# Layer-0 expert stages of a macaron transformer: row normalisation moved from VectorE to ScalarE, transposed a block later, and routing tables in PSUM

## The chip, the cores and the metric

One core of a Trainium2 chip runs the whole program. The metric is device time in microseconds (us) of one execution, as the median of several runs. PE is TensorE, DVE is VectorE, ACT is ScalarE, POOL is GpSimd, SP issues DMAs.

## The reference, cut to what matters

The input is 16 x 256 tokens of width 128 in fp32. Three layer-0 sublayers (experts, attention, experts) are followed by three of layer 1. The change touches the two layer-0 expert sublayers alone:

```
def _layernorm(x, axis=-1, eps=1e-05):
    m = jnp.mean(x, axis=axis, keepdims=True)
    v = jnp.var(x, axis=axis, keepdims=True)
    return (x - m) / jnp.sqrt(v + eps)
...
        shared = jax.nn.silu(x @ shared_w_gate.T) * (x @ shared_w_up.T) @ shared_w_down.T
        shared = shared * jax.nn.sigmoid(x @ shared_gate_w.T)
        logits = x @ gate_w.T
        probs = jax.nn.softmax(logits.astype(jnp.float32), axis=-1)
        rw, sel = jax.lax.top_k(probs, TOP_K)
...
        gu = jnp.einsum('nd,edf->nef', x, w_gate_up)
        g, h = jnp.split(gu, 2, axis=-1)
        h = jax.nn.silu(g) * h
        expert_out = jnp.einsum('nef,efd,ne->nd', h, w_down, combine)
...
    x = x + 0.5 * _L0_ffn_ref(_layernorm(x, axis=-1), ...)
```

All 16 experts are computed for every token, and the top-2 weights (zero elsewhere) scale their outputs.

## The kernel before

The code is written engine by engine, with an instruction order set by hand and semaphores between engines. The 4096 tokens are cut into 8 groups of 512 (four tiles of 128 rows). A layer-0 expert sublayer is called a pass here; it goes through the 8 groups, six of them in a hardware loop of two groups per iteration, and there are two passes. A group has 11 blocks, k = 0 to 10: eight pairs of experts and three pieces of the shared expert.

A block k is a pipeline over the engines. PE makes the gate and up products of block k (`up0`, 3 + 3 matmuls of 512 columns, because each fp32 factor is split into a high and a low part), and spreads the expert weight of each token over partitions (`spread0`). ACT takes Silu of the gate (line 590, "silu(k)" here). DVE multiplies it by the up product (line 1400, "S(k)") and by the spread weight (line 1415, "U(k)"). ACT rounds the result to its high part (line 584, "hi(k)"), POOL subtracts to get the low part (line 454, "lo(k)"), and PE applies the down matrix (`down0`, 3 matmuls, lines 775 to 777). PE runs ahead: its block k holds, in this order, the spread of k + 1, the products of k + 2 and the down matmuls of k - 1.

Among the blocks of a group lies the preparation of the next one. In k = 0 DVE takes mean and variance of the next group's rows (`stats`); in k = 1 POOL raises variance + eps to the power -0.5 (line 435, `rstd`), behind lo(0) on its queue; in k = 2 DVE normalises the four tiles (`norm_of`, line 1217) between S(2) and U(2), and after U(2) adds the finished previous group to x (`add_out`, line 1333). At the end of its block 2 PE waits for both and transposes the normalised tiles (`front_T`, line 781). ACT copies them in k = 4, PE computes the 17 router logits in k = 4. From the end of k = 5 to k = 9 DVE does the routing, a chain of 18 small steps with a wait between any two, woven between S and U of the blocks, two steps at a time. Its tables of 64 or 68 columns (`tab(i)`) lie in SBUF, in `rt`. POOL supplies one exponential (line 439), in front of lo(7). At the end of its block 9 PE transposes the resulting weights (`comb_T`, line 781 from `cm`), which DVE finishes at line 1297.

`RB` and `TB` are two names of PSUM bank 6: transposes land there, and the logits take its columns 0 to 127.

Of the kernel before, what the change touches and what calls it, by code (L numbers as in the profile page):

```python
# [18 lines left out]
ALU = mybir.AluOpType  # L19
# [35 lines left out]
LO = 32  # L55
HI_BY_ACT = (1, 3)
EPS = 1e-5
BIG = 1.0e30
INV = float(D) ** -0.5

# [24 lines left out]
def program(nc, x_in, small_in, sel_in, w0_in, w1_in, w2_in, bias_in, ids_in, out):  # L85
# [4 lines left out]
    with ExitStack() as ctx:  # L90
        def sb(name, shape, dt=F32):
            return ctx.enter_context(nc.sbuf_tensor(name, shape, dt))
# [85 lines left out]
        gates = sb("gates", [P, 3, 2 * TILES])  # L178
        cm = sb("cm", [P, TILES, P], F32R)
        hold = sb("hold", [P, 2])  # L180
        rt = sb("rt", [P, 8, TILES * (E0 + 1)])
        mx = sb("mx", [P, 8, TILES])
        rmx = sb("rmx", [P, 8, TILES])
        rsum = sb("rsum", [P, 2, TILES])
# [32 lines left out]
        s_bhi, s_blo = sem("s_bias_rows_high"), sem("s_bias_rows_low")  # L217
        s_out = sem("s_out")

        s_ve, s_rstd, s_xn = sem("s_var_eps"), sem("s_rstd"), sem("s_xn")  # L220
        s_T, s_xh, s_xl = sem("s_xn_transposed"), sem("s_xT_high"), sem("s_xT_low")
        s_ct = sem("s_comb_transposed_copied")
        s_yT, s_xo = sem("s_yT"), sem("s_x_updated_by_ffn")
# [201 lines left out]
        @block.gpsimd  # L425
        def _(pool):
            nc.gpsimd.memset(mhalf[:], -0.5).then_inc(s_mhalf, 1)
            nc.gpsimd.memset(euler[:], math.e).then_inc(s_mhalf, 1)
            nc.gpsimd.memset(ones[:], 1.0).then_inc(s_ones, 1)
            pool.wait_ge(s_mhalf, 2)  # L430

            def power(s_in, s_done, n, p):

                pool.wait_ge(s_in, n + 1)
                nc.gpsimd.tensor_tensor(rstd[:, p, :], ve[:, p, :], mhalf[:], ALU.pow).then_inc(s_done, 1)  # L435

            def route_exp(r):
                pool.wait_ge(r0["d"], r + 1)
                nc.gpsimd.tensor_tensor(gates[:, 1], euler[:, 0:2 * TILES], gates[:, 0], ALU.pow).then_inc(r0["exp"], 1)

            def ffn0(m, r, g, p, nxt, to):
                for k in range(N0):
                    if k == 7 and nxt:
                        route_exp(nxt[2])
                    if k == 1 and nxt:
                        power(s_ve, s_rstd, m + 1, 1 - p)
                    if k == 5 and to == 0:
                        power(a0["ve1"], a0["rstd1"], 0, 0)
                        power(a0["ve1"], a0["rstd1"], 1, 1)
                    if k == 10 and to == 0:  # L450
                        power(a0["ve2"], a0["rstd2"], 0, 0)
                    M, n = rows(k), slot0(p, k)
                    pool.wait_ge(s_uh, r * N0 + k + 1)
                    nc.gpsimd.tensor_tensor(lo[0:M, n, :], work[0:M, 1, n, :], hi[0:M, n, :].bitcast(F32),  # L454
                                            ALU.subtract).then_inc(s_ul, 1)
                if to == 0:
                    power(a0["ve2"], a0["rstd2"], 1, 1)

            def front0(m, r, g, p):
                power(s_ve, s_rstd, m, p)  # L460
                route_exp(r)

            none = lambda *a: None

            def step0(n, p, second, norm):
                if norm and second:
                    power(a0["ve2"], a0["rstd2"], n + 1, 1 - p)

                for k in (0, 1):
                    pool.wait_ge(s_w12h, n * 2 + k + 1)  # L470
                    high, low = slice(2 * k * H1, (2 * k + 1) * H1), slice((2 * k + 1) * H1, (2 * k + 2) * H1)
                    one = bass.ds(n, 1)
                    nc.gpsimd.tensor_tensor(experts[:, one, low], experts_raw[:, one, low], experts[:, one, high].bitcast(F32),
                                            ALU.subtract).then_inc(s_w12l, 1)
                if norm:
                    if isinstance(n, int) and n == GROUPS - 2:
                        power(s_ve, s_rstd, GROUPS, 0)
                    else:
                        power(a0["ve1"], a0["rstd1"], n + 2, p)

            front0(0, 0, 0, 0)

            def send_rows(q, tiles):
                to = slot_rows[:].rearrange("a (b c) -> (a b) c", c=ROW)
                pool.wait_ge(m_ids, q + 1)
                pool.wait_ge(m_pos, q + 1)
                for j in tiles:
                    for k in (0, 1):
                        nc.gpsimd.indirect_dma_start(to, bass.IndirectOffsetOnAxis(pos[:, q % ROW_RING, j, k:k + 1], 0),  # L489
                                                     row[:, q % ROW_RING, j, :], None).then_inc(m_rows[q % ROW_RING], 16)  # L490

            def route_power(q):
                power(m_ve, m_rstd, q, 2 + q % 2)

            def route_rows():
                pool.wait_ge(s_zero, 16)
                route_power(0)
                route_power(1)
                for g in range(GROUPS):
                    if g + 2 < GROUPS:  # L500
                        route_power(g + 2)
                    send_rows(g, range(TILES))

            def scatter(u, i):
                t = MOE_TILES * u + i
                pool.wait_ge(m_to, t + 1)
                pool.wait_ge(m_yo, t + 1)
                for b in range(BLOCKS):
                    nc.gpsimd.indirect_dma_start(y_rows[:], bass.IndirectOffsetOnAxis(to_row[:, t % 4, b:b + 1], 0),  # L509
                                                 ysb[:, t % 2, b, :], None).then_inc(m_sc[t % 2], 16)  # L510

            def moe(u):
                for i in range(MOE_TILES):
                    scatter(u, i)

            def attn1_and_route():
                power(a1["ve1"], a1["rstd1"], 0, 0)
                power(a1["ve1"], a1["rstd1"], 1, 1)
                for n in range(GROUPS + 3):
                    if 1 <= n < GROUPS - 1:  # L520
                        power(a1["ve1"], a1["rstd1"], n + 1, (n + 1) % 2)
                    if n >= 3:
                        send_rows(GROUPS + n - 3, (0, 1))
                    if 1 <= n <= GROUPS:
                        route_power(GROUPS + n - 1)
                    if n >= 3:
                        send_rows(GROUPS + n - 3, (2, 3))

            ffn_groups(pool, 0, 0, 0, ffn0, none, to=0)
            attn_groups(pool, step0, lambda n, p: route_exp(GROUPS))  # L530
            ffn_groups(pool, 1, 0, 1, ffn0, none)
            route_rows()
            moe(0)
            attn1_and_route()
            moe(1)
# [3 lines left out]
        def _(act):  # L539
# [38 lines left out]
            def back0(m, r, g, p, nxt, to):  # L578
                def high(k):
# [3 lines left out]
                        act.wait_ge(s_dn, r * N0 + k - 2)  # L583
                    A(hi[0:M, n, :], work[0:M, 1, n, :], ACT.Copy).then_inc(s_uh, 1)  # L584

                kind, mn, rn, gn, pn = nxt or (None,) * 5
                for k in range(N0):
                    M = rows(k)
                    act.wait_ge(s_gate, r * N0 + k + 1)
                    A(work[0:M, 0, slot0(p, k), :], GATE[(p + k) % 2][0:M, :], ACT.Silu).then_inc(s_silu, 1)  # L590
                    if k:
                        high(k - 1)
                    if k == 1 and not (isinstance(g, int) and g == 0):
                        take_y(r)
                    if nxt and k == 4:
                        take_xT(mn, pn)
                    if nxt and k == 10:
                        take_comb(r0, rn, mn, pn)
# [172 lines left out]
        def _(pe):  # L771
# [88 lines left out]
            def back0(m, r, g, p, nxt, to):  # L860
                kind, mn, rn, gn, pn = nxt or (None,) * 5
                last = N0 if kind == 0 else 0
                for k in range(N0):
# [9 lines left out]
                        down0(r - 1, 1 - p, N0 - 1)  # L873
                    if k == 1 and not is_first(g):
                        out_T(s_yT, r)
                    if nxt and k == 2:
                        pe.wait_ge(s_xo, m + 1)
                        front_T(mn, pn)
                    if nxt and k == 4:
# [299 lines left out]
        def _(dve):  # L1179
# [40 lines left out]

            def stats(ch, m, g, p):
                yield from variance(ch, lambda j: tile_of(g, j), p)
                plus_eps(p).then_inc(s_ve, 1)

            def norm_of(m, g, p):
# [5 lines left out]
                V.tensor_tensor(xl[:, p, :], TB[:], xh[:, p, :].bitcast(F32), ALU.subtract).then_inc(s_xl, 1)  # L1231

            def tab(i, w):
                return rt[:, i, 0:TILES * w].rearrange("p (j e) -> p j e", j=TILES)

            def route_max(ch, s, r, E, w):

# [62 lines left out]
            def route0(ch, r):  # L1300
# [14 lines left out]
                ch.mark(V.tensor_tensor(rmx[:, 5, :], gates[:, 1, 0:TILES], first, ALU.mult))  # L1315
                yield
                ch.need()
                ch.mark(V.tensor_tensor(tab(5, E0), tab(6, E0), over(rmx[:, 5, :], E0), ALU.mult))
                yield
                ch.need()  # L1320
                ch.mark(V.tensor_tensor(tab(7, E0 + 1)[:, :, 0:E0], tab(4, E0), tab(5, E0), ALU.add))
                yield
                ch.need()
                yield from comb_parts(ch, r0, tab(7, E0 + 1), E0 + 1)
# [64 lines left out]
            def back0(m, r, g, p, nxt, to):  # L1389
# [5 lines left out]
                for k in range(N0):  # L1395
# [5 lines left out]
                    if nxt:  # L1401
                        if k == 0:
                            some(ahead, 1)
                        if k == 2:
                            norm_of(mn, gn, pn)
                        if k >= 6:
                            some(routing, 2)
                    if to == 0 and 6 <= k < N0 - 1:
# [467 lines left out]
```

## Time and profile before

| | us |
|---|---|
| median of 3 runs | 1244.14 |
| lowest and highest | 1241.49, 1247.68 |
| the profiled execution, its own time | 1244.18 |
| its span in the profile | 1242.4 |
| first pass of the expert stages, about | 20 to 245 |
| second pass, about | 370 to 595 |
| one loop iteration (two groups) | 57.09 |

The profile gives the busy time of each engine and, by instruction, start, duration and what ended the idle time before it. The profiled execution is 0.04 us from the median. Of its 1244.18 us, 1.8 lie outside the span.

### The profile page before, as it was taken

The page shows a single profiled execution, that of the slowest core. Times are in us where ns is not written, and L with a number is a line of the kernel's source. Part 1 is how long each engine was busy: PE and PEld are TensorE (multiplying, and loading weights), DVE is VectorE, ACT ScalarE, POOL GpSimd, SP SyncE. Part 2 cuts the span into 40 slices and gives each one's busy share as a digit, 9 for nine tenths or more (in the row PEclk, how much of TensorE's full clock was granted, in tenths as well). Part 3 has the DMA queues.
Part 4 walks back from the last instruction along what each step waited for, and adds up shares of the span by engine and source line. Part 5 has one row for each costly group of instructions (what it writes and reads, how often), then busy time and mean ns, then how long its engine had stood idle before and what let it go on. Part 6 is the DMA issues. An engine that isn't in the chain of part 4 may idle for free.

```text
span 1242.4 us, 17034 instructions
## 1 busy us (share of the span) xinstructions
PE 1012.7 (82%) x4796; PEld 792.4 (64%) x4796; DVE 904.0 (73%) x2728; ACT 617.9 (50%) x1199; POOL 642.0 (52%) x583
## 2 busy tenths in 40 slices
PE   4999999967789999999666399998378863999980
PEld 3777777755667777778444287776156652777770
DVE  6888888968868888887544377777388853777774
ACT  4555555554545555555211077666266620666763
POOL 2555565533415655555377446556115664366661
PEclk9999999989989999999655599999589975999995
DMA  9950000000000000000011556762310115667636
GB/s 335 417 213 1 0 0 0 1 1 0 1 1 1 1 1 0 0 0 1 9 49 51 199 195 238 240 241 87 112 35 29 38 40 187 208 223 245 222 117 216
DMA packets 44919, 122.80 MB, mean 99 GB/s; under 512 B 8240, under 2 KB 21168, under 8 KB 38960
## 3 DMA queue, kind: packets, MB, share of 16 engines
q1 hardware_dynamic: 34864, 101.24, 22.7%
q0 software_dynamic: 9984, 20.73, 5.3%
q8 instruction: 30, 0.49, 0.2%
q14 instruction: 41, 0.34, 0.1%
HBM read 31.25 MB, written 42.27 MB: 59 GB/s over the span
## 4 chain that ended last, share of the span: by engine, by line
PE 22%; DVE 15%; POOL 15%; issue 12%; DMA 9%; ACT 6%; DVEq 0%; POOLq 0%; ACTq 0%; SPq 0%
DMA y_rows<-ysb,to_row 7%; POOL slot_rows L489 6%; POOL y_rows L509 6%; PE bank L775 3%; PE bank L781 3%; PE bank L777 3%; PE bank L776 3%; POOL lo L454 2%; DVE xn L1217 2%; DVE lo L1756 2%; DMA y_pairs<-y_rows 1%; PE bank L1125 1%; PE bank L1021 1%; PE bank L1116 1%; ACT work L653 1%
## 5 line engine op out<-in xcount | busy, mean ns | idle before, releaser
L454 POOL TENSOR_TENSOR lo<-work,hi 128x512 fp32r<-128x512 f32 (+1 forms) x176 | 227.7, 1294 | 197.4 <-ACT hi L584 197.3
L509 POOL DMA_INDIRECT y_rows<-ysb,to_row x184 | 187.2, 1017 | 159.6 <-DVE ysb L1725 115.7
L584 ACT ACTIVATE hi<-work 128x512 fp32r<-128x512 f32 (+1 forms) x176 | 111.3, 632 | 169.9 <-DVE work L1415 168.7
L489 POOL DMA_INDIRECT slot_rows<-row,pos x128 | 125.3, 979 | 61.4 <-issue 34.6
L775 PE MATMUL bank<-xh,w_high 128*128 128x512 f32 (+1 forms) x352 | 141.1, 401 | 2.8 <-ACT work L590 1.5
L1756 DVE TENSOR_TENSOR lo<-work,hi 128x512 fp32r<-128x512 f32 x184 | 126.8, 691 | 20.7 <-ACT hi L655 17.0
L777 PE MATMUL bank<-xh,w_low 128*128 128x512 f32 (+1 forms) x352 | 139.3, 396 | 0.0
L776 PE MATMUL bank<-xl,w_high 128*128 128x512 f32 (+1 forms) x352 | 138.9, 395 | 0.0
L1400 DVE TENSOR_TENSOR work<-work,bank 128x512 f32<-128x512 f32 (+1 forms) x176 | 120.0, 682 | 24.8 <-ACT work L590 20.6
L653 ACT ACTIVATE work<-bank,staged 128x512 f32<-128x512 f32 x184 | 129.8, 707 | 8.3 <-PE bank L777 8.0
L1415 DVE TENSOR_TENSOR work<-work,bank 128x512 f32<-128x512 f32 (+1 forms) x176 | 120.1, 682 | 9.9 <-DVE work L1400 1.2
L435 POOL TENSOR_TENSOR rstd<-ve,mhalf 128x4 f32<-128x4 f32 x56 | 57.7, 1032 | 124.5 <-DVE ve L1212 124.3
L590 ACT ACTIVATE work<-bank 128x512 f32<-128x512 f32 (+1 forms) x176 | 102.3, 590 | 38.1 <-PE bank L777 36.5
L634 ACT ACTIVATE xh<-bank 128x512 fp32r<-128x512 f32 x46 | 27.6, 599 | 139.1 <-PE bank L781 139.1
L775 PE MATMUL bank<-xh,staged 128*128 128x512 f32 x184 | 82.0, 446 | 3.3 <-DVE xl L1718 3.1
L775 PE MATMUL bank<-hi,staged 128*128 128x512 f32 x184 | 74.9, 407 | 7.4 <-DVE lo L1756 7.0
L775 PEld LDWEIGHTS bank<-xh,w_high 128*128 128x128 f32 (+1 forms) x352 | 66.2, 188 | 17.9 <-ACT work L590 1.9
L777 PEld LDWEIGHTS bank<-xh,w_low 128*128 128x128 f32 (+1 forms) x352 | 65.8, 187 | 15.9
L776 PEld LDWEIGHTS bank<-xl,w_high 128*128 128x128 f32 (+1 forms) x352 | 66.2, 188 | 14.5
L775 PE MATMUL bank<-hi,w_high 128*128 128x512 f32 (+1 forms) x176 | 70.8, 402 | 4.4 <-POOL lo L454 4.4
L776 PE MATMUL bank<-xl,staged 128*128 128x512 f32 x184 | 73.9, 402 | 0.0
L777 PE MATMUL bank<-xh,staged 128*128 128x512 f32 x184 | 73.9, 402 | 0.0
(220 smaller groups left out, 2372.6 us busy)
## 6 DMA issues: line engine op xcount, KB each, us to landing
staged<-experts SPq DMA_DIRECT2D x46, 1028.0 KB, 5.0
slot_rows<-row SPq DMA_DIRECT2D x1, 19008.0 KB, 51.9
xg<-slot_rows SPq DMA_DIRECT2D x46, 264.0 KB, 4.2
y_pairs<-y_rows SPq DMA_DIRECT2D x16, 512.0 KB, 5.1
experts_raw<-w_all SPq DMA_DIRECT2D x2, 2048.0 KB, 14.4
y_rows<-ysb,to_row POOLq DMA_INDIRECT x184
w_raw<-w_all SPq DMA_DIRECT2D x4, 520.0 KB, 6.9
slot_rows<-row,pos POOLq DMA_INDIRECT x128, 2.3
```

The lines of the kernel that those rows point to most:

```text
L454: nc.gpsimd.tensor_tensor(lo[0:M, n, :], work[0:M, 1, n, :], hi[0:M, n, :].bitcast(F32), ALU.subtract).then_inc(s_ul, 1)
L489: nc.gpsimd.indirect_dma_start(to, bass.IndirectOffsetOnAxis(pos[:, q % ROW_RING, j, k:k + 1], 0), row[:, q % ROW_RING, j, :], None).then_ ...
L509: nc.gpsimd.indirect_dma_start(y_rows[:], bass.IndirectOffsetOnAxis(to_row[:, t % 4, b:b + 1], 0), ysb[:, t % 2, b, :], None).then_inc(m_s ...
L584: A(hi[0:M, n, :], work[0:M, 1, n, :], ACT.Copy).then_inc(s_uh, 1)
L590: A(work[0:M, 0, slot0(p, k), :], GATE[(p + k) % 2][0:M, :], ACT.Silu).then_inc(s_silu, 1)
L653: A(work[:, 0, n % RING, :], RINGB[n % RING][:], ACT.Gelu, bias=b).then_inc(m_he, 1)
L775: MM(dst, w_hi, x_hi, start=start, stop=False)
L776: MM(dst, w_hi, x_lo, start=False, stop=False)
L777: return MM(dst, w_lo, x_hi, start=False, stop=stop)
L1400: V.tensor_tensor(S, S, UP[(p + k) % 2][0:M, :], ALU.mult).then_inc(s_t, 1)
L1415: V.tensor_tensor(U, S, CB2[(p + min(k, PAIRS)) % 2][0:M, :], ALU.mult).then_inc(s_u, 1)
L1756: V.tensor_tensor(l, he, h.bitcast(F32), ALU.subtract).then_inc(m_lo, 1)
```

## The change

Five things change, all in the layer-0 expert stages. (1) DVE no longer normalises the next group's rows in block 2. Instead `stats` also writes minus the mean (`minus_m`), POOL multiplies it by rstd (`shift`, a second small POOL operation behind rstd, with a wait on rstd between them), and ACT computes x * rstd + shift for the four tiles (`normed`), behind hi(1) in its block 2. (2) PE transposes at the end of block 3. (3) The routing tables 0, 2, 4, 5, 6 and 7 lie in free columns of the logits' PSUM bank; tables 3 and 8 stay in SBUF. (4) The product that overwrote table 5 goes to table 8. (5) In the two places where DVE still normalises (the first group of each pass), POOL computes `shift` too, and nobody reads it.

```
+TAB_AT = {0: 128, 2: 192, 4: 320, 5: 384, 6: 448, 7: 0}
+TAB_SB = (3, 8)
...
+            def scale_and_shift(m, p):
+                power(s_ve, s_rstd, m, p)
+                pool.wait_ge(s_rstd, m + 1)
+                nc.gpsimd.tensor_tensor(shift[:, p, :], minus_m[:, p, :], rstd[:, p, :], ALU.mult).then_inc(s_shift, 1)
...
                     if k == 1 and nxt:
-                        power(s_ve, s_rstd, m + 1, 1 - p)
+                        scale_and_shift(m + 1, 1 - p)
...
+                def normed(m, g, p):
+                    act.wait_ge(s_shift, m + 1)
+                    for j in range(TILES):
+                        last = A(xn[:, p, j:j + 1, :], tile_of(g, j), ACT.Identity, bias=shift[:, p, j:j + 1],
+                                 scale=rstd[:, p, j:j + 1])
+                    last.then_inc(s_xn, 1)
...
+                    if nxt and k == 2:
+                        normed(mn, gn, pn)
                     if nxt and k == 4:
                         take_xT(mn, pn)
...
-                    if nxt and k == 2:
+                    if nxt and k == 3:
                         pe.wait_ge(s_xo, m + 1)
                         front_T(mn, pn)
...
             def stats(ch, m, g, p):
                 yield from variance(ch, lambda j: tile_of(g, j), p)
+                V.tensor_scalar(minus_m[:, p, :], mv[:, p, :, 0], -1.0, None, ALU.mult)
                 plus_eps(p).then_inc(s_ve, 1)
...
             def tab(i, w):
-                return rt[:, i, 0:TILES * w].rearrange("p (j e) -> p j e", j=TILES)
+                if i in TAB_SB:
+                    return rt[:, TAB_SB.index(i), :].rearrange("p (j e) -> p j e", j=TILES)
+                a = TAB_AT[i]
+                return RB[:, a:a + TILES * w].rearrange("p (j e) -> p j e", j=TILES)
...
-                ch.mark(V.tensor_tensor(tab(5, E0), tab(6, E0), over(rmx[:, 5, :], E0), ALU.mult))
+                ch.mark(V.tensor_tensor(tab(8, E0), tab(6, E0), over(rmx[:, 5, :], E0), ALU.mult))
...
-                ch.mark(V.tensor_tensor(tab(7, E0 + 1)[:, :, 0:E0], tab(4, E0), tab(5, E0), ALU.add))
+                ch.mark(V.tensor_tensor(tab(7, E0 + 1)[:, :, 0:E0], tab(4, E0), tab(8, E0), ALU.add))
...
-                        if k == 2:
-                            norm_of(mn, gn, pn)
```

On ACT, blocks 2 and 3 of the loop's first group stand so before the change: silu(2), hi(1), silu(3), hi(2); `work<-bank` is Silu, `hi<-work` the rounding.

```order
L590 ACTIVATE work<-bank 128x512 [waits s0_gate]
L584 ACTIVATE hi<-work 128x512 [waits s0_scaled]
L589 REGISTER_ALU
L590 ACTIVATE work<-bank 128x512 [waits s0_gate]
L584 ACTIVATE hi<-work 128x512 [waits s0_scaled]
```

With the change the same stretch of ACT reads:

```order
L606 ACTIVATE work<-bank 128x512 [waits s0_gate]
L593 ACTIVATE hi<-work 128x512 [waits s0_scaled]
L596 REGISTER_ALU
L598 ISA [waits s_shift]
L598 ACTIVATE xn<-x_sb,shift,rstd 128x128
...
L605 REGISTER_ALU
L606 ACTIVATE work<-bank 128x512 [waits s0_gate]
L593 ACTIVATE hi<-work 128x512 [waits s0_scaled]
```

Four normalisations, each with an address instruction (ISA) ahead of it, now stand between hi(1) and silu(3), and the wait for `shift` is at their head.

On PE, the end of block 2 of the same group before the change (bank 1 and 3 hold the products of block 4, bank 4 the down sum, bank 6 the transposes):

```order
L777 MATMUL bank3<-xh,w0_low 128x512
L775 MATMUL bank4<-hi,w0_high 128x512 [waits s0_low]
L776 MATMUL bank4<-lo,w0_high 128x512
L777 MATMUL bank4<-hi,w0_low 128x512
L877 REGISTER_ALU
L788 REGISTER_ALU [waits s_x_updated_by_ffn]
L781 MATMUL bank6<-small_sb,xn 128x128 [waits s_xn]
```

and the end of block 3 with the change (banks 0 and 2 hold the products of block 5):

```order
L856 MATMUL bank7<-combT,sel 128x512 [waits s0_scaled]
L836 REGISTER_ALU
L793 MATMUL bank0<-xh,w0_high 128x512 [waits s0_silu]
...
L793 MATMUL bank2<-xh,w0_high 128x512 [waits s0_gated]
...
L793 MATMUL bank4<-hi,w0_high 128x512 [waits s0_low]
L794 MATMUL bank4<-lo,w0_high 128x512
L795 MATMUL bank4<-hi,w0_low 128x512
L895 REGISTER_ALU
L806 REGISTER_ALU [waits s_x_updated_by_ffn]
L799 MATMUL bank6<-small_sb,xn 128x128 [waits s_xn]
```

The spread of block 4, the six products of block 5 and the three down matmuls of block 2 now stand ahead of the transposes, not behind them; the products wait for silu(3) and S(3), the down matmuls for lo(2).

## Rows read from the trace of the kernel before

**Rows 1.** Busy time by stretch (one loop iteration): PE, PEld, DVE, ACT, POOL; clock.
```profile
477.56:534.65 57.09, 55.40 (x258) 43.90 (x257) 49.38 (x119) 29.57 (x53) 33.44 (x27) 1.00 0.00 0
```

**Rows 2.** Waits of PE, 0 to 600 us: total us, times, longest.
```profile
PE bank L781 <- DVE x_sb L1333: 6.8, 12, 0.6
PE bank L781 <- DVE cm L1297: 5.0, 13, 1.6
```

**Rows 3.** Timeline of PE in one group: start, duration, line.
```profile
518.58 0.47 PE L775 MATMUL bank<-hi,w_high 128*128 128x512 f32 x1
...
521.41 0.40 PE L775 MATMUL bank<-hi,w_high 128*128 128x512 f32 x1
...
521.87 0.39 PE L777 MATMUL bank<-hi,w_low 128*128 128x512 f32 x1
522.84 0.65 PE L781 MATMUL bank<-small_sb,xn 128*128 128x128 f32 x4 [0.58 <-DVE x_sb L1333]
...
539.66 0.40 PE L777 MATMUL bank<-hi,w_low 128*128 128x512 f32 x1
540.35 0.66 PE L781 MATMUL bank<-small_sb,cm 128*128 128x128 f32 x4 [0.28 <-DVE cm L1297]
```

**Rows 4.** Timeline of DVE in the same group.
```profile
517.69 0.69 DVE L1415 TENSOR_TENSOR work<-work,bank 128x512 f32<-128x512 f32 x1
...
519.44 2.08 DVE L1217 TENSOR_SCALAR xn<-x_sb,mv,rstd 128x128 f32 x4 [0.46 <-POOL rstd L435]
...
536.06 0.17 DVE L1307 TENSOR_SCALAR gates<-gates 128x8 f32<-128x8 f32 x1
...
540.06 0.23 DVE L1297 SCALAR_TENSOR_TENSOR cm<-rt,cm 128x68 fp32r<-128x68 f32 x1
```

**Rows 5.** Timeline of POOL in the same group.
```profile
517.14 1.29 POOL L454 TENSOR_TENSOR lo<-work,hi 128x512 fp32r<-128x512 f32 x1 [1.95 <-ACT hi L584]
518.39 1.01 POOL L435 TENSOR_TENSOR rstd<-ve,mhalf 128x4 f32<-128x4 f32 x1
...
533.05 1.64 POOL L439 TENSOR_TENSOR gates<-euler,gates 128x8 f32<-128x8 f32 x1
534.65 1.30 POOL L454 TENSOR_TENSOR lo<-work,hi 128x512 fp32r<-128x512 f32 x1
```

**Rows 6.** Timeline of ACT in the same group.
```profile
518.95 0.58 ACT L590 ACTIVATE work<-bank 128x512 f32<-128x512 f32 x1
522.15 0.63 ACT L584 ACTIVATE hi<-work 128x512 fp32r<-128x512 f32 x1 [2.62 <-DVE work L1415]
522.68 0.58 ACT L590 ACTIVATE work<-bank 128x512 f32<-128x512 f32 x1
```

**Rows 7.** Two routing lines over the run: shortest/median/longest ns.
```profile
L1288 DVE TENSOR_TENSOR rt<-rt,rmx x16: 224/1317/1352, 18.9 to 563.3; 128x64 f32<-128x64 f32 x16
L1318 DVE TENSOR_TENSOR rt<-rt,rmx x16: 224/1082/1091, 20.0 to 566.6; 128x64 f32<-128x64 f32 x16
```

**Rows 8.** Timeline of DVE and POOL in layer-0 attention.
```profile
324.61 0.17 DVE L1453 TENSOR_SCALAR mx<-mx 128x4 f32<-128x4 f32 x1
...
324.86 2.50 POOL L473 TENSOR_TENSOR experts<-experts_raw,experts 128x512 fp32r<-128x512 f32 x2
...
326.17 1.22 DVE L1453 TENSOR_SCALAR mx<-mx 128x4 f32<-128x4 f32 x1
```

**Rows 9.** Timeline of ACT at the end: four activations with one pointer operand.
```profile
1223.54 1.28 ACT L627 ACTIVATE y_pairs<-y_pairs,share 128x128 f32<-128x128 f32 x4 [12.65 <-DMA y_pairs<-y_rows]
```

**Rows 10.** Groups of instructions by form: count, busy us, mean ns, idle before.
```profile
L568 ACT ACTIVATE xT<-bank,attn_sb 128x512 f32<-128x512 f32 x8 | 6.3, 790 | 4.5 <-PE bank L781 4.4
L572 ACT ACTIVATE xT<-bank 128x512 f32<-128x512 f32 x8 | 4.8, 597 | 16.2 <-PE bank L781 16.1
L427 POOL MEMSET mhalf<- 128x4 f32 x1 | 0.1, 102 | 0.3 <-POOLq L1870 0.3
```

**Rows 11.** Groups of DVE instructions, 395 to 595 us: count, busy us, mean ns.
```profile
L1245 DVE TENSOR_TENSOR rt<-bank,rmx 128x64 f32<-128x64 f32 x6 | 1.3, 224 | 0.0
L1240 DVE TENSOR_REDUCE rmx<-bank 128x4 f32<-128x64 f32 x6 | 1.4, 225 | 6.4 <-PE bank L794 6.4
```

More of the change, by code:

```diff
@@ L180, in program @@
         hold = sb("hold", [P, 2])
-        rt = sb("rt", [P, 8, TILES * (E0 + 1)])
+        rt = sb("rt", [P, 2, TILES * E0])
+        minus_m = sb("minus_m", [P, 2, TILES])
+        shift = sb("shift", [P, 2, TILES])
         mx = sb("mx", [P, 8, TILES])
@@ L218, in program @@
         s_out = sem("s_out")
-        s_ve, s_rstd, s_xn = sem("s_var_eps"), sem("s_rstd"), sem("s_xn")
+        s_ve, s_rstd, s_shift, s_xn = sem("s_var_eps"), sem("s_rstd"), sem("s_shift"), sem("s_xn")
         s_T, s_xh, s_xl = sem("s_xn_transposed"), sem("s_xT_high"), sem("s_xT_low")
@@ L459, in front0 @@
             def front0(m, r, g, p):
-                power(s_ve, s_rstd, m, p)
+                scale_and_shift(m, p)
                 route_exp(r)
@@ L476, in step0 @@
                     if isinstance(n, int) and n == GROUPS - 2:
-                        power(s_ve, s_rstd, GROUPS, 0)
+                        scale_and_shift(GROUPS, 0)
                     else:
```

## Prediction

> **What bounds the kernel now.** I read the busy time by stretch first. In a loop iteration of the expert stages, two groups of 28.5 us, PE is busy for 55.40 of 57.09 us at full clock, DVE for 49.38, ACT and POOL for little more than half [rows 1]. The reader is to see that PE is the bound and that only its gaps can be won: work taken off DVE or ACT is worth nothing unless it closes one. PE's busy time counts matmuls until their modelled ends, so I looked for the gaps in its timeline. Matmuls of 512 columns start 0.23 us apart (521.41 to 521.87 is two steps). After the down matmul at 521.87 PE could go on at 522.10, and its transposes of the normalised rows start at 522.84, waiting for `add_out`: a gap of 0.74 us. After 539.66 it could go on at 539.89, and the transposes of the routing weights start at 540.35, waiting for the last routing step: 0.46 us [rows 3]. The waits over both passes show the same two releasers 12 and 13 times [rows 2]; by the code 7 groups in each pass prepare a successor, 14 in all, and I take both gaps 14 times. That is 14 x 1.20 = 16.8 us within reach.
>
> Why these come late is seen on DVE and POOL. `add_out` stands behind U(2), and U(2) behind the normalisation, which starts at 519.44 when rstd is done and lasts 2.08 us [rows 4]. POOL works back to back there: lo(0) to 518.43, rstd to 519.40 [rows 5]. In routing, lines 1288 and 1318 take 0.22 us when alone, and 1.32 and 1.08 in the median [rows 7]; both stand where POOL runs a lo. Meanwhile U(1) from 517.69 to 518.38, with one operand in PSUM, takes its usual 0.69 us wholly inside lo(0) [rows 4, 5]. So it is the DVE operations with all tensors in SBUF that stand still while POOL reads.
>
> **The change, part by part.**
>
> *Transposes a block later, rows normalised on ACT.* The gap of 0.74 us goes: by the end of block 3 `add_out`, no longer behind the normalisation, is long done. What is late next is ACT's queue, since silu(3), hi(2) and through them lo(2) stand behind `normed`. I follow it in the group of the rows. rstd ends at 519.40. Then comes `shift`, an operation that no row shows: a POOL product of 128x4. From below it costs what a POOL memset of that size does, 0.10 [rows 10]; from above what the power of that size does, 1.01. The powers of 4 and 8 columns take 1.01 and 1.64 [rows 5], so 0.16 per column and about 0.4 that doesn't depend on them. A plain product lies between 0.10 and 0.4: I take 0.25, and 0.05 for the wait, so `shift` is there at 519.70 and ACT starts at 519.75.
>
> Four activations with one pointer operand take 1.28 us [rows 9]. Two pointers on an activation cost 790 - 597 = 193 ns [rows 10], so one costs 0.097, and four with two pointers take 1.28 + 4 x 0.097 = 1.67. The address instructions ahead of them I cost at nothing, hidden under the activation in front; if they aren't, see the last rival. The next activation starts about 0.1 us before the last one ends, as silu at 522.68 behind a hi of 522.15 + 0.63 does [rows 6]. So silu(3) starts at 521.33 (518.95 before), hi(2) 0.53 later at 521.86 and ends at 522.49, lo(2) runs from 522.56 to 523.85. A down matmul starts 0.15 us after its lo: 518.58 after 518.43 [rows 3, 5]. So the down matmuls of block 2 can start at 524.00. PE, with no gap at 522.10, wants them after one spread and six products, 7 x 0.23 = 1.61 later, at 523.71. **A new gap of 0.29 us** stands where 0.74 stood. The products of block 5 themselves aren't held up: silu(3) is done at 521.91, and they want it at 522.33. lo(1), now behind `shift` on POOL, ends at about 519.70 + 1.29 = 520.99, and PE wants it at 521.41 [rows 3]: hidden with 0.27 to spare, and a `shift` above 0.5 would use that up.
>
> *Minus the mean.* One more 128x4 operation on DVE, 0.17 us [rows 8], ahead of variance + eps. It is hidden: rstd waits for POOL (its row shows no idle time behind lo(0) [rows 5]), not for DVE.
>
> *Tables in PSUM.* The operations of lines 1288 and 1318 now have one operand in PSUM, like U, and should fall to 0.22 us, 1.10 and 0.86 less. Reading PSUM costs nothing visible: 224 ns from the bank, and 224 for the same form from SBUF [rows 7, 11]. Of line 1288's 1.10 I count nothing. Line 1307 behind it is a small operation from SBUF to SBUF with a scalar, and line 1453, of that kind, took 0.17 us with POOL idle and 1.22 while POOL read, ending with POOL's operation [rows 8]. Line 1307 also waits for POOL's exponential, behind which lo(7) starts at once [rows 5], so it takes over the stall. Here the Trainium skill, page "SBUF — State Buffer", section "Who interferes with whom", says the same as a rule: DVE operations in a two-port mode, such as tensor_scalar, or with two SBUF inputs exclude GpSimd for a whole instruction. The trace agrees, with 0.17 against 1.22 us in rows 8, and by that rule alone the sum stays as it is. Line 1318 has PSUM-reading steps behind it, and its 0.86 us arrive: the last routing step, done at 540.29 [rows 4], is done at 539.43, against the 539.89 at which PE wants it. Both move with PE, since the logits start the chain. **The gap of 0.46 closes**, with 0.46 to spare. What no row shows is a small DVE write into PSUM. From below it costs nothing more; from above I double the operation, 0.22 each. Behind line 1307 there are three (1313, 1314, 1321), so at most 0.66, which would leave a gap of 0.2. I take nothing, as for reading.
>
> *The rest.* `shift` for the first group of each pass lies on an idle POOL; the new semaphore costs nothing beyond what is counted.
>
> **Sum.** Per group 0.74 + 0.46 - 0.29 = 0.91 us, 14 groups: 12.7 us. From 1244.18, the profiled execution's own time, which is the median to 0.04 us, that gives **1231.5 us**, 1.0% less. Bounds of this case: `shift` at 0.10 makes 14.8 us (1229.4); at 0.4, 10.6 (1233.6); PSUM writes at their upper bound take 2.8 off (1234.3). The case's own range is 1228 to 1237.5. The Trainium skill, "GPSIMD Engine Reference", section 3.1, has 4497 ns for a tensor_tensor of 2048 columns; with the 1.29 us of lo at 512 columns a line gives about 0.23 us for four columns, an estimate. By it the sum would be 0.3 us better.
>
> **Rivals.**
>
> *One gap closes, the other is replaced.* `shift` is near 0.6 to 0.7, or silu and hi wait a little more in ACT's queue, and the new gap is as long as the old 0.74; or the routing weights still come late, because another step takes over line 1318's stall. Then 0.45 us per group remains: 6.3 us, 1237.9. For it speaks that line 1307 shows how a stall moves; against it, that the steps behind 1318 read PSUM.
>
> *No change.* A `shift` that costs as much as the power, 1.01: lo(1) comes 0.5 us late and lo(2) 0.76 later than above, a gap of about 1.05 us. Per group 0.15 is left, 2.1 us: 1242. Both POOL operations are software on the same engine, which speaks for it; that lo does 128 times the columns in 1.29 us speaks against.
>
> *Slower: ACT's queue is held too long.* From rstd's end to silu(3)'s start I count 1.93 us. Each us more is a us of PE's gap, and at 1.93 + 0.91 = 2.84 us the gain is gone. If `shift` costs 1.01 and each activation, with its address instruction exposed, 0.7 us instead of 0.4, it is 3.9 us and the groups are 1.05 us longer: 14.7 us, 1259. In rows 9 the addresses are constants, in the loop they are not, which leaves room for it. A rule that speaks for DVE stands in the Trainium skill, "ScalarE: Activation LUTs", section "Rules for kernel authors": simple multiplies and adds belong on VectorE, not ScalarE. No row here has this normalisation on ACT.
>
> **Chances.** The main case 0.58, one gap 0.20, no change 0.12, slower 0.10. A change of 0.5%, 6.2 us, is about what a measurement of this kernel can tell from none: faster means below 1237.9. Half of the one-gap case lies there: faster 0.68; its other half, the no-change case: same 0.22; slower 0.10. The range that leaves out the slower case and the best tail is **1228 to 1242**.
>
> **What would show it.** In the profile after, PE's transposes of normalised rows wait for nothing; a wait for lo of about 0.3 us appears at a down matmul once per group; the transposes from `cm` wait for nothing; line 1318's successor takes 0.22 us while line 1307's takes about 1.2; an iteration lasts about 55.3 us. `shift` much over 0.25 us, activations over 0.42 each, or a second gap of PE behind silu(3) or lo(1) would make the forecast wrong.

## The result, and the profile after

| | before | after |
|---|---|---|
| median, us | 1245.27 (4 runs, 1241.49 to 1247.68) | 1229.76 (4 runs, 1227.85 to 1233.01) |
| profiled execution; its span | 1244.18; 1242.4 | 1229.75; 1228.0 |
| one loop iteration (two groups) | 57.09 | 54.80 |
| second pass, from the second exponential on POOL to the eighth (six groups) | 171.20 | 164.48 |

The changed kernel takes 0.9883 of the time before, with a 95% interval of 0.9858 to 0.9907: 1.2% faster. The forecast was 1231.5.

One loop iteration in the profile after, with the columns of [rows 1]:

```profile
467.46:522.26 54.80, 54.72 (x258) 44.13 (x257) 42.36 (x112) 32.44 (x61) 33.77 (x29) 1.00 0.00 0
```

PE is now busy for all of it but 0.08 us; DVE has lost 7 us and ACT gained 3. (Busy time counts matmuls to their modelled ends, so a pause of 0.2 us doesn't show in it and has to be read from the timeline.) Per group the iteration is 1.145 us shorter, where 0.91 was forecast.

PE in a group of the profile after (start, duration), which answers to [rows 3]:

```profile
484.18 0.39 PE L795 MATMUL bank<-xh,w_low 128*128 128x512 f32 x1
484.62 0.50 PE L793 MATMUL bank<-hi,w_high 128*128 128x512 f32 x1
484.96 0.40 PE L794 MATMUL bank<-lo,w_high 128*128 128x512 f32 x1
...
485.42 0.60 PE L799 MATMUL bank<-small_sb,xn 128*128 128x128 f32 x4
...
499.91 0.39 PE L795 MATMUL bank<-hi,w_low 128*128 128x512 f32 x1
500.14 0.60 PE L799 MATMUL bank<-small_sb,cm 128*128 128x128 f32 x4
```

Both kinds of transposes start one step of 0.23 us behind the matmul in front: the gaps of 0.74 and 0.46 are closed. At 484.18 the new one stands: PE could go on at 484.41 and goes on at 484.62, and the second matmul after the pause comes 0.34 us later instead of 0.23, so that the pause costs 0.21 + 0.11.

POOL in the same group:

```profile
479.09 1.02 POOL L439 TENSOR_TENSOR rstd<-ve,mhalf 128x4 f32<-128x4 f32 x1
480.19 0.20 POOL L444 TENSOR_TENSOR shift<-minus_m,rstd 128x4 f32<-128x4 f32 x1
480.34 1.30 POOL L463 TENSOR_TENSOR lo<-work,hi 128x512 fp32r<-128x512 f32 x1
483.26 1.30 POOL L463 TENSOR_TENSOR lo<-work,hi 128x512 fp32r<-128x512 f32 x1 [1.63 <-ACT hi L593]
```

ACT in the same group:

```profile
480.54 1.65 ACT L598 ACTIVATE xn<-x_sb,shift,rstd 128x128 f32 x4 [0.70 <-POOL shift L444]
482.10 0.57 ACT L606 ACTIVATE work<-bank 128x512 f32<-128x512 f32 x1
482.57 0.61 ACT L593 ACTIVATE hi<-work 128x512 fp32r<-128x512 f32 x1
```

The two are one chain: shift at 480.39, the rows to 482.19, silu(3), hi(2) at 483.18, lo(2) at 484.56, and PE's matmul at 484.62. From rstd's end to silu(3)'s start it is 1.99 us (1.93 forecast).

DVE's routing in the same group:

```profile
494.31 0.23 DVE L1310 TENSOR_TENSOR bank<-bank,rmx 128x64 f32<-128x64 f32 x1
495.05 1.17 DVE L1329 TENSOR_SCALAR gates<-gates 128x8 f32<-128x8 f32 x1 [0.51 <-POOL gates L448]
...
497.83 0.22 DVE L1340 TENSOR_TENSOR rt<-bank,rmx 128x64 f32<-128x64 f32 x1
...
499.08 0.23 DVE L1319 SCALAR_TENSOR_TENSOR cm<-bank,cm 128x68 fp32r<-128x68 f32 x1
```

L1310 and L1340 are lines 1288 and 1318 of before: 0.23 and 0.22 us, no longer 1.32 and 1.08 [rows 7]. L1329 is line 1307, which took 0.17 [rows 4] and has inherited the stall. The last step ends at 499.31, 0.83 us before PE wants it.

### The profile page after: what moved, and what is told of

It is laid out like the page before. It is cut to its first block, busy times and chain, and to the rows that moved or that the text cites. A ratio compares the mean times of both kernels' runs of the same rounds, so it can differ in the third digit from the quotient of the medians.

```text
span 1228.0 us, 17114 instructions
## 1 busy us (share of the span) xinstructions
PE 1010.6 (82%) x4796; PEld 795.3 (65%) x4796; DVE 856.2 (70%) x2688; ACT 637.6 (52%) x1255; POOL 644.9 (53%) x599
## 4 chain that ended last, share of the span: by engine, by line
PE 26%; POOL 16%; DVE 13%; issue 11%; DMA 9%; ACT 6%; DVEq 0%; POOLq 0%; ACTq 0%; SPq 0%
DMA y_rows<-ysb,to_row 8%; POOL slot_rows L498 6%; POOL y_rows L518 6%; PE bank L793 4%; PE bank L794 4%; PE bank L795 4%; PE bank L799 3%; POOL lo L463 3%; DVE lo L1776 2%; PE bank L1143 1%; DVE xn L1235 1%; DMA y_pairs<-y_rows 1%; PE bank L1134 1%; PE bank L1039 1%; DVE work L1484 1%
```

## The experiments

The change has three parts: the rows on ACT, the transposes in block 3, the tables in PSUM. Six more kernels have one or two of them, so that all eight combinations can be compared. All ratios are to before (medians of 1244.7 to 1245.5 us beside these runs), with 95% intervals; "iteration" is the time of two groups in the profile.

| rows, transposes | tables in SBUF: iteration, ratio | tables in PSUM: iteration, ratio |
|---|---|---|
| DVE, block 2 | 57.09, before | 55.69, 0.9907 [0.9890, 0.9924] |
| ACT, block 2 | 55.53, 0.9932 [0.9906, 0.9957] | 54.15, 0.9820 [0.9805, 0.9835] |
| DVE, block 3 | 58.72, 1.0085 [1.0055, 1.0115] | 55.39, 0.9897 [0.9864, 0.9930] |
| ACT, block 3 | 58.10, 1.0044 [1.0027, 1.0061] | 54.80, the change, 0.9883 [0.9858, 0.9907] |

**Tables alone.** Lines of `tab` and table 8 as in the change, all else as before.

> The kernel before with the routing tables in PSUM and nothing else (rows still normalised on DVE, transposes in block 2). My theory, two separate gaps of PE: the gap of 0.46 us in front of the transposes from cm goes, the gap of 0.74 us in front of the transposes of the normalised rows stays, line 1318's successor takes 0.22 us and line 1307's about 1.2. An iteration takes about 56.0 us (57.09 less 2 x 0.55) and the run about 7 us less than before, ratio 0.994. Rival, the tables matter only beside an ACT that normalises, or DVE's lighter load as a whole is what pays: ratio 0.999 to 1.0. Rival, the tables are the whole gain: ratio 0.988 as with the full change.

Median 1234.13, ratio 0.9907: the first theory in kind, with more gain than the 0.994 that it gave. The gap before the transposes from `cm` is closed; the other stays, as PE's timeline in this kernel shows:

```profile
483.78 0.39 PE L779 MATMUL bank<-hi,w_low 128*128 128x512 f32 x1
484.73 0.43 PE L783 MATMUL bank<-small_sb,xn 128*128 128x128 f32 x2 [0.57 <-DVE x_sb L1338]
```

The iteration is 1.40 us shorter, 0.70 per group, where the gap alone was 0.46. Most of the rest is at the down matmuls of lo(0), where PE pauses 0.15 + 0.07 and 0.07 + 0.08 us in the two groups of before and 0.06 here.

**Rows on ACT and transposes in block 3, tables in SBUF.**

> The full change with the routing tables back in SBUF: rows normalised on ACT, transposes in block 3. My theory: the gap of 0.74 us is replaced by one of 0.2 to 0.3 us behind lo(2), and lines 1288 and 1318 take 1.3 and 1.1 us again, so the gap of about 0.45 us in front of the transposes from cm stays or is a little smaller. An iteration takes about 56.0 us, the run about 7 us less than before, ratio 0.994. Rival, moving the normalisation frees so much of DVE that the routing comes early enough by itself: ratio 0.988, the same as the full change, and the tables in PSUM are worth nothing.

Median 1251.96: slower than before, which neither theory had. POOL and DVE at the start of routing in this kernel (two engines of one timeline):

```profile
509.36 1.30 POOL L461 TENSOR_TENSOR lo<-work,hi 128x512 fp32r<-128x512 f32 x1 [0.49 <-ACT hi L591]
509.56 1.17 DVE L1276 SCALAR_TENSOR_TENSOR rt<-rt,small_sb 128x64 f32<-128x64 f32 x1
```

and the same places in the profile of before:

```profile
500.09 1.29 POOL L454 TENSOR_TENSOR lo<-work,hi 128x512 fp32r<-128x512 f32 x1 [0.47 <-ACT hi L584]
500.40 0.23 DVE L1240 TENSOR_REDUCE rmx<-bank 128x4 f32<-128x64 f32 x1 [1.05 <-PE bank L794]
...
501.43 0.22 DVE L1259 SCALAR_TENSOR_TENSOR rt<-rt,small_sb 128x64 f32<-128x64 f32 x1
```

L1276 is line 1259 of before, routing's second step, with both inputs in SBUF. Before, lo(5) ended at 501.38 and the step began at 501.43: a stall was missed by 0.05 us, since DVE had to wait 1.05 us for the logits. With the transposes a block later, DVE waits for `xh` ahead of S(5) and U(5) instead, lo(5) comes later against routing, and the step stands still until lo(5) ends. Routing then ends later, and PE's timeline has pauses of 0.50 us before the products that wait for S(9) and before the transposes from `cm`:

```profile
517.93 0.39 PE L793 MATMUL bank<-xh,w_low 128*128 128x512 f32 x1
518.66 0.50 PE L791 MATMUL bank<-xh,w_high 128*128 128x512 f32 x1 [0.34 <-DVE work L1417]
...
520.14 0.40 PE L793 MATMUL bank<-hi,w_low 128*128 128x512 f32 x1
520.87 0.66 PE L797 MATMUL bank<-small_sb,cm 128*128 128x128 f32 x4 [0.34 <-DVE cm L1314]
```

Three more kernels test this reading. **Rows on ACT, transposes left in block 2** undoes the move alone:

```
-                    if nxt and k == 3:
+                    if nxt and k == 2:
                         pe.wait_ge(s_xo, m + 1)
```

> Rows on ScalarE with their transposes left in block 2, routing's tables left in SBUF. Theory A (in the kernel with rows on ScalarE and transposes in block 3 it was the later transposes that cost, since lo(5) then runs when routing's second step wants SBUF): that step is back at 0.22 us, the gap before the transposes of normalised rows is closed, the 0.46 us gap before the transposes from cm stays. Two groups take 57.09 - 2 x 0.74 = 55.6 us, the ratio to before is 0.990 to 0.993. Theory B (the activations on ScalarE cost by themselves, by holding hi and lo back): two groups take 57 us or more, ratio 1.000 to 1.005, with gaps at the products from hi.

Median 1235.44, iteration 55.53: theory A. The step is back at 0.23 us, and PE pauses 0.46 and 0.41 us before `cm`. **Transposes in block 3 alone** makes the same edit the other way in the kernel of before:

> The kernel before with its transposes moved to block 3 and nothing else. Theory A (what the move costs is the place of routing against lo(5), and that place does not depend on who normalises): the gap before the transposes of normalised rows is closed, but routing's second step takes 1.17 us instead of 0.22, and VectorE, that still has the rows, falls behind; two groups take 57.0 to 58.7 us, ratio 0.999 to 1.008. Theory B (it takes ScalarE's rows to delay lo so far; by itself the move closes the gap): two groups 55.5 to 56.2 us, ratio 0.990 to 0.996.

Median 1255.7: theory A, a little past the upper ends that it gave. The step's row over the run (count, shortest/median/longest ns) has the stall without any activation moved:

```profile
L1259 DVE SCALAR_TENSOR_TENSOR rt<-rt,small_sb x16: 224/1173/1209, 16.1 to 567.5; 128x64 f32<-128x64 f32 x16
```

**One table in PSUM** is the slow kernel with only table 0 moved, the step's first input (the step before writes it):

```
             def tab(i, w):
+                if i == 0:
+                    return RB[:, 128:128 + TILES * w].rearrange("p (j e) -> p j e", j=TILES)
```

> Rows on ScalarE and transposes in block 3 as in the slow kernel with both, but table 0, the first operand of routing's second step, in PSUM; all others in SBUF. Theory A (that step's 1.17 us is the stall that makes that kernel slow): the step is back at 0.22 us, two groups take 56.2 to 57.1 us instead of 58.10, ratio 0.988 to 0.996. Theory B (the stall only moves on to the next step with operands in SBUF, or is not what holds PE): two groups 57.8 us or more, ratio 1.002 or more.

Median 1238.40, ratio 0.9948 [0.9930, 0.9965], iteration 56.21: theory A. Moving this one operand is worth 13.6 us of the slow kernel's median, or 12 by the two ratios to before. The step's row over the run:

```profile
L1278 DVE SCALAR_TENSOR_TENSOR rt<-bank,small_sb x16: 217/217/226, 15.1 to 551.0; 128x64 f32<-128x64 f32 x16
```

**The whole change with the transposes in block 2** (the edit above).

> The full change with PE's transposes back at the end of block 2. In the trace of the full change ACT ends the normalisation at 482.19 and add_out ends at 481.54, and PE's block 2 ends at 482.82, so the transposes should find their data 0.6 us early. My theory: no gap in front of them, the gap of 0.2 us behind lo(2) shrinks by about the 0.4 us that the transposes take ahead of it and goes, so the iteration is 54.4 to 54.8 us and the ratio to before 0.985 to 0.988. Rival, the block's delay is what removes the gap: the transposes wait again by 0.5 us or more per group, ratio 0.992 to 0.995.

Median 1223.23, ratio 0.9820, 0.5% better than the change and a little better than the theory's 0.985. Its iteration:

```profile
462.97:517.12 54.15, 54.15 (x258) 44.27 (x257) 42.57 (x114) 32.22 (x60) 33.81 (x29) 1.00 0.00 0
```

PE has no pause over 0.09 us left. The new gap is gone, since the transposes now stand ahead of the down matmuls of lo(2), which PE so wants about 0.4 us later. **The whole change with the rows behind hi(2)** reaches the same from ACT's side:

```
-                    if nxt and k == 2:
+                    if nxt and k == 3:
                         normed(mn, gn, pn)
```

> The full change with ACT's normalisation one block later, behind silu(3) and hi(2). My theory, ACT's queue behind the wait for shift makes the remaining gap: silu(3) and hi(2) no longer wait, lo(2) is early, the gap of 0.21 us at the down matmuls of block 2 goes; the normalisation runs from about 481.5 to 483.2 on the full change's clock, and the transposes at 485.4 still find their data. An iteration takes about 54.3 us, some 3 us less for the run, ratio to before 0.985 to 0.987. Rival, lo(2) is late for another reason (U(2) or POOL's own queue): the gap stays and the ratio is 0.988.

Median 1224.46, ratio 0.9825 [0.9803, 0.9846], iteration 54.16: the gap was the rows' place in ACT's queue.

**Tables in PSUM and transposes in block 3, rows on DVE.**

> Tables in PSUM and transposes in block 3, rows left on VectorE. Theory A (both gaps are waits; a block's delay alone is more than the 0.74 us by which the rows are late, and the tables in PSUM cannot be stalled by lo): both gaps closed without a single activation moved, and lo(2) not held back either; two groups take 54.2 to 54.8 us, ratio 0.982 to 0.988. Theory B (VectorE needs the 2.08 us that the rows take): routing, begun a block later, ends after the transposes from cm want it; a gap of 0.3 to 1.2 us per group there, two groups 55.4 us or more, ratio 0.990 or more.

Median 1232.95, iteration 55.39: the size is about theory B's, the place is neither's. (The profiled execution took 1241.29 us, so its iteration and not its span is compared.) There is no gap before the transposes from `cm`; PE loses some 0.6 us per group around blocks 2 and 3, where DVE runs late, in three pauses of 0.04 to 0.16 us with a late second matmul behind each. DVE in this kernel:

```profile
485.61 2.07 DVE L1219 TENSOR_SCALAR xn<-x_sb,mv,rstd 128x128 f32 x4 [0.41 <-POOL rstd L437]
487.60 0.67 DVE L1420 TENSOR_TENSOR work<-work,bank 128x512 f32<-128x512 f32 x1
488.20 0.67 DVE L1338 TENSOR_TENSOR x_sb<-x_sb,bank 128x512 f32 x1
488.80 0.67 DVE L1405 TENSOR_TENSOR work<-work,bank 128x512 f32<-128x512 f32 x1
```

PE in the same stretch:

```profile
489.15 0.40 PE L779 MATMUL bank<-xh,w_low 128*128 128x512 f32 x1
489.52 0.50 PE L777 MATMUL bank<-xh,w_high 128*128 128x512 f32 x1
489.86 0.40 PE L778 MATMUL bank<-xl,w_high 128*128 128x512 f32 x1
```

S(3), at 488.80, ends at 489.47 and PE's product into its bank follows at 489.52. So a PE that doesn't pause for the transposes overtakes a DVE that spends 2.07 us on the rows (part of which is itself a stall under lo(1), see the account below). With the tables in PSUM, rows on ACT are worth 0.77 us per group in block 2, where they close the gap, and 0.30 in block 3, the new gap already paid. The move by itself shortens this pair's iteration by 0.30 us (55.69 to 55.39), which the medians can't tell from nothing.

**A second power in front of shift**, in the whole change:

```
                 power(s_ve, s_rstd, m, p)
+                nc.gpsimd.tensor_tensor(spare[:, p, :], ve[:, p, :], mhalf[:], ALU.pow)
                 pool.wait_ge(s_rstd, m + 1)
```

> The whole change with one more power of 128x4 (about 1.02 us) in front of shift, its output used by nothing. Theory A (ScalarE's queue is held from shift to the end of the rows, so what shift is late by, hi(2), lo(2) and the product from them are late by): the 0.21 us gap at the second block's down product grows to 1.2 us, two groups take 56.7 to 56.9 us, the time is 14 us above the change, ratio to before 0.998 to 1.001. Theory B (there is slack between hi(2) and its product that takes most of it): two groups under 55.6 us, ratio under 0.992.

Median 1242.41, ratio 0.9979 [0.9960, 0.9998], iteration 56.52. The size is near theory A's, 0.86 us per group for a shift that is done 0.88 us later, but not at one place: PE pauses 0.43 us for lo(1), which stands behind shift on POOL, and 0.37 us for lo(2). PE in this kernel:

```profile
491.50 0.39 PE L797 MATMUL bank<-xh,w_low 128*128 128x512 f32 x1
492.16 0.51 PE L795 MATMUL bank<-hi,w_high 128*128 128x512 f32 x1 [0.28 <-POOL lo L465]
...
494.49 0.40 PE L797 MATMUL bank<-xh,w_low 128*128 128x512 f32 x1
495.09 0.50 PE L795 MATMUL bank<-hi,w_high 128*128 128x512 f32 x1 [0.20 <-POOL lo L465]
```

**The same second power with the rows behind hi(2).**

> The second power of 128x4 in front of shift again, but with the rows' activations queued on ScalarE behind hi(2), and transposes in block 3. Theory A (the second power costs because hi(2) stands behind the rows in ScalarE's queue): shift is a microsecond late here too, and is hidden, since the rows have a block to spare; only lo(1), which stands behind shift on GpSimd, is late; two groups take 54.2 to 54.6 us, ratio 0.982 to 0.986. Theory B (GpSimd's extra microsecond delays lo(1) and with it the products whatever stands on ScalarE): two groups 55.5 us or more, ratio over 0.990.

Median 1235.22, ratio 0.9907 [0.9878, 0.9936], iteration 55.29: between the two, so each theory has half. lo(2) is no longer late, but lo(1) is, as POOL shows:

```profile
483.52 1.01 POOL L444 TENSOR_TENSOR spare<-ve,mhalf 128x4 f32<-128x4 f32 x1
484.50 0.21 POOL L446 TENSOR_TENSOR shift<-minus_m,rstd 128x4 f32<-128x4 f32 x1
484.65 2.53 POOL L465 TENSOR_TENSOR lo<-work,hi 128x512 fp32r<-128x512 f32 x2
```

PE wants lo(1) at 485.56 and gets it at 485.99.

**The sum of one in PSUM**, in the best kernel (the change with block 2): line 1307's result and the reciprocal's input go to free columns of the bank.

```
-                ch.mark(V.tensor_scalar(gates[:, 2, :], gates[:, 1, :], 1.0, None, ALU.add))
+                ch.mark(V.tensor_scalar(RB[:, 256:256 + 2 * TILES], gates[:, 1, :], 1.0, None, ALU.add))
```

> Rows on ScalarE, tables in PSUM, transposes in block 2, and the sum of one (the 128x8 that took over the stall of about 1.17 us) and its reciprocal's operand in free columns of the same PSUM bank. Theory A (a stall needs both operand and result in SBUF; PE is the bound of this iteration, so a free VectorE buys nothing): the sum takes 0.15 to 0.25 us instead of 1.17, two groups stay at 54.1 to 54.2 us, ratio 0.980 to 0.984. Theory B (VectorE's last stall still holds a bank back somewhere): two groups under 53.9 us, ratio under 0.979. Theory C (the stall is passed on to the next instruction with both in SBUF, the product of two gates, 128x4): that one goes from about 0.15 to 1 us, time as in A.

Median 1223.86, ratio 0.9820 [0.9793, 0.9848], iteration 54.16: theory A. The last stall goes, and nothing is won, since PE is the bound. The sum's row over the run:

```profile
L1329 DVE TENSOR_SCALAR bank<-gates x16: 169/170/170, 19.5 to 544.2; 128x8 f32<-128x8 f32 x16
```

## Why the prediction was right, and where it was not

**Why the rows came late.** The prediction took DVE's 2.08 us for the four rows [rows 4] as what they cost. The trace of before also has the same form in layer-0 attention, where POOL has nothing running, and on POOL, in the group of [rows 4], lo(1) beside it:

```profile
267.32 1.11 DVE L1217 TENSOR_SCALAR xn<-x_sb,mv,rstd 128x128 f32 x4 [1.27 <-POOL rstd L435]
...
519.37 1.30 POOL L454 TENSOR_TENSOR lo<-work,hi 128x512 fp32r<-128x512 f32 x1
```

Row by row over most of the first pass it reads (count, shortest/median/longest ns):

```profile
L1217 DVE TENSOR_SCALAR xn<-x_sb,mv,rstd x28: 332/336/1319, 86.1 to 240.3; 128x128 f32 x20, 128x128 f32<-128x128 f32 x8
```

In the group of [rows 4] the first of the four normalisations starts at 519.44, 0.07 us behind the start of lo(1), takes 1.31 us and so ends with it; the other three take 0.34 each. Some 0.97 of the 2.08 us are thus the stall that the prediction saw in routing alone, and it has a part in both gaps. As an estimate, rows on DVE without that stall would let `add_out` end at 521.75 instead of 522.72, ahead of the 522.10 at which PE wants it: the first gap might close with no row moved to ACT. No run tests this, and the runs don't tell how much of what the rows on ACT gain is the stall avoided and how much is DVE's load.

**Transposes a block later, rows on ACT.** The chain was read rightly: shift 0.20 us (0.25 forecast), the four activations 1.65 (1.67), the new gap 0.21 (0.29), or 0.32 with the late second matmul. That the products of block 5 and lo(1) are in time holds too. What failed is that the step called both edits part of closing the 0.74 us. Rows on ACT close it with the transposes left where they were (e.g. 54.15 against 55.69 us with the tables in PSUM), and moving these then costs 0.65 us per iteration, the new gap.

**The gaps as separate terms.** The sum added 0.74 and 0.46 as if each edit owned one. The rows and the tables do add up: 1.56 and 1.40 us of an iteration apart, 2.94 together, in block 2. The move adds to neither: it costs 2.57 us on top of the rows while the tables are in SBUF, and 0.65 once they are in PSUM. With the rows on DVE it costs 1.63 us with the tables in SBUF, and in PSUM it gains 0.30. The prediction did not see that the move puts one more routing step under a lo, and no rival had it either. The total came right because the tables in PSUM keep that step from standing still; that was luck, since the working wanted the tables there for another gap.

**Tables in PSUM.** Right in its mechanism: line 1288's gain passed on to line 1307 (1.17 us; 1.2 forecast), line 1318's arrived, the last step in time with 0.83 us to spare (0.46 forecast), and writes into PSUM at 0.22 to 0.23 us, as from SBUF to SBUF. The prediction left out a third stalled step, line 1279 (0.93 us in the median before, 0.23 as L1301 after), and gave the tables 0.46 us a group where they bring 0.70 alone. The Trainium skill, page "SBUF — State Buffer", section "Who interferes with whom", says that a DVE instruction with at most one SBUF input, outside the two-port modes, does not contend with GpSimd. The trace agrees: one operand moved, 217 ns against 1173.

**The sum's size.** Forecast 0.91 us per group, measured 1.145 in the loop. The terms measured: 0.74 and 0.45 for the two gaps; 0.16 for the pause before the down matmuls of lo(0), which the prediction did not count; 0.10 for the matmuls behind the two transposes, that no longer follow a pause (0.36 us from the transposes' start instead of 0.41); less 0.31 for the new gap (0.32 and 0.30 in the two groups). Their sum is 1.14. Over the whole run the profiled executions differ by 14.4 us, where 14 times 1.145 would be 16.0: the first expert pass starts 0.65 us later after, and groups at the edges of the loop gain less (six groups of the second pass 6.72 us, 1.12 each).

**The rivals.** "No change" put a shift of 1.01 us at 1242; with a second power in front, shift is done 0.88 us later behind rstd than in the change and the time is 1242.4. "Slower" put the break-even at 2.84 us from rstd's end to silu(3); in that run it is 2.86 (489.71 to 492.57) and the iteration is still 0.57 us shorter than before, as the gain was larger. The slope of one came out: silu(3) is 0.87 us later than in the change and the group 0.86 longer, though part of the pause now stands at lo(1). Neither price was met, as shift takes 0.20. The Trainium skill, page "ScalarE: Activation LUTs", section "Rules for kernel authors", says that simple multiplies and adds belong on VectorE. By duration the trace agrees: four rows take 1.65 us on ACT and 1.11 on DVE when POOL is idle. Beside lo they take 2.08 on DVE [rows 4], and in each pair of the table the iteration is shorter with the rows on ACT, so beside lo the bare duration does not decide.

Left open: why the pause before the down matmuls of lo(0) shrinks. On ACT, hi(10) follows the start of the copy to `combT` after 0.49 us with the change and after 0.68 and 0.70 before; whether that passes on to hi(0) and lo(0) was not tried by itself.

## What to carry to other kernels

A gap on the bounding engine names the wait that ends last, not the edit that is needed: make the parts of a change one by one, since here, with the rows on ACT, one of three was superfluous and harmful, and most of its harm was hidden by another. When work is moved against a second engine's, look for short steps that just miss that engine's long operations (0.05 us here), and give such steps an operand in PSUM (or, where only one tensor is read, the result) before moving anything. Compare an operation's time with the same form where the other engine is idle, before taking it for its cost. Where a step is to be late on a queue, let it stand behind the work that the bounding engine wants next.

## What the runs showed of the hardware

Behind pauses of 0.14 to 0.50 us PE's second matmul of 512 columns came 0.30 to 0.34 us after the first instead of 0.23, with the clock granted in full (1.00): each such pause cost some 0.1 us more than its own length. The same 0.31 to 0.33 us stand behind each set of transposes without a pause (480.42 to 480.74 in the profile after). A POOL product of 128x4 takes 0.20 us, a power of that size 1.01. A DVE operation held up by lo ends with it (509.56 + 1.17 against 509.36 + 1.30), is shown as busy for all of it, and leaves lo's 1.29 to 1.30 us unchanged. Four normalisations of 128x128 take 1.11 us on DVE with POOL idle, 2.08 when the first starts 0.07 us behind the start of a lo, and 1.65 on ACT.
